# R without padding and with one scaling a level; scores per head in row halves; a block-diagonal state

**Profile.** One profiled execution on the slowest core, in us unless ns is written; L12 is line 12 of the kernel. 1 busy time (PEld: TensorE's weight loads), 2 busy tenths in 40 slices (PEclk: granted clock), 3 DMA queues, 4 the chain that ended last, 5 costly groups with the idle time before them and its releaser, 6 DMA issues. The chain is left out here.

```text
span 978.6 us, 16182 instructions
## 1 busy us (share of the span) xinstructions
PE 768.7 (79%) x4639; PEld 573.6 (59%) x4639; DVE 631.1 (64%) x2386; ACT 344.3 (35%) x711; POOL 604.9 (62%) x875
## 2 busy tenths in 40 slices
PE   3367988988898888888898661599999999999600
PEld 1044677765676666666676551377777777777500
DVE  1428999989898898989999653143344334334266
ACT  2033244454345443453444221234334333433200
POOL 6213456887788777887787766155555555555654
PEclk9768999999999999999999755799999999999955
DMA  4992000000000000000000000323322323321089
GB/s 136 358 426 96 1 2 9 18 21 15 18 22 15 20 11 23 14 23 14 17 23 15 23 23 28 93 67 78 94 67 75 100 64 83 87 74 53 29 245 269
DMA packets 75509, 69.69 MB, mean 71 GB/s; under 512 B 8878, under 2 KB 67105, under 8 KB 74418
## 3 DMA queue, kind: packets, MB, share of 16 engines
q1 hardware_dynamic: 54450, 28.48, 10.9%
q10 hardware_dynamic: 11776, 23.40, 6.2%
q0 software_dynamic: 9216, 17.07, 5.4%
HBM read 28.48 MB, written 42.53 MB: 73 GB/s over the span
## 5 line engine op out<-in xcount | busy, mean ns | idle before, releaser
L499 POOL DMA_INDIRECT back<-yo,dest x160 | 156.3, 977 | 59.6 <-issue 59.6
L635 ACT ACTIVATE hid<-bank,b_now 128x512 f32<-128x512 f32 x160 | 109.6, 687 | 178.0 <-PE bank L838 177.3
L846 PEld LDWEIGHTS bank<-w2s,hid 128*128 128x128 f32 x1280 | 149.1, 192 | 18.6 <-issue 18.6
L486 POOL DMA_INDIRECT sent<-pay,slot x128 | 133.6, 1043 | 36.2 <-issue 34.0
L846 PE MATMUL bank<-w2s,hid 128*128 128x128 f32 x1280 | 149.2, 275 | 0.0
L738 PE MATMUL scores<-R,K 128*128 128x128 f32 x896 | 130.9, 294 | 17.9 <-DVE R L989 11.6
L838 PE MATMUL bank<-gotT,w1s 128*128 128x512 f32 x320 | 144.7, 595 | 0.1
L738 PEld LDWEIGHTS scores<-R,K 128*128 128x128 f32 x896 | 117.9, 202 | 44.9 <-DVE R L989 22.5
L1110 DVE TENSOR_TENSOR yo<-bank,b_rep 128x512 f32<-128x512 f32 x40 | 27.7, 692 | 174.8 <-PE bank L846 169.4
L443 POOL TENSOR_TENSOR K<-K,total 128x256 f32<-128x256 f32 x96 | 73.0, 761 | 60.4 <-PE scores L738 60.3
L992 DVE COPY_PREDICATED A<-level_mask,scores 128x512 f32<-128x512 uint8 x112 | 99.2, 885 | 3.5
(11 more groups left out here) (184 smaller groups left out, 1444.5 us busy)
## 6 DMA issues: line engine op xcount, KB each, us to landing
sent<-hid ACTq DMA_DIRECT2D x8, 1320.0 KB, 18.5
got<-sent SPq DMA_DIRECT2D x40, 264.0 KB
back<-hid ACTq DMA_DIRECT2D x8, 1024.0 KB, 19.4
hid<-back SPq DMA_DIRECT2D x32, 256.0 KB, 4.4
x_all<-in_attn_query_dram SPq DMA_DIRECT2D x16, 256.0 KB, 2.8
out_dram<-x_all ACTq DMA_DIRECT2D x16, 256.0 KB, 4.1
back<-yo,dest POOLq DMA_INDIRECT x160
w1s<-in_ffn_w_dram SPq DMA_DIRECT2D x8, 256.0 KB, 2.8
```

The lines of the kernel that those rows point to most:

```text
L486: g.indirect_dma_start(out=sent[:, :], out_offset=bass.IndirectOffsetOnAxis(ap=slot[:, q, k:k + 1], axis=0), in_=pay[:, q, k // TOPK, :], ...
L499: g.indirect_dma_start(out=back[:, :], out_offset=bass.IndirectOffsetOnAxis(ap=dest[:, i % FT, j:j + 1], axis=0), in_=yo[:, q, j, :], in_o ...
L635: a.activation(hid[:, i % 2, f, :], bank[f][:, :], ACT.Gelu_apprx_tanh, bias=b1_now[:, half, f:f + 1]).then_inc(S["gelu_ready"], 1)
L846: last = m.matmul(bank[4 + q][:, j * C:(j + 1) * C], hid[:, q, f, j * P:(j + 1) * P], w2s[:, buf, f, :], start=(f == 0), stop=(f == FB - 1))
```

**Starting point.**

- time, median of 3: 979.62 us (979.51 to 981.43)
- span of the profiled execution: 978.6 us (its own device time is not recorded apart from the three above)
- TensorE matmul busy: 768.7 us (79%)
- VectorE busy: 631.1 us (64%)
- GpSimd busy: 604.9 us (62%)
- TensorE weight load busy: 573.6 us (59%)
- ScalarE busy: 344.3 us (35%)
- granted TensorE clock, mean: 0.910

**Task.**

```python
def step(S, inputs):                       # S: (batch, head, 64, 64)
    rt, kt, vt, wt = inputs
    kv = kt[..., :, None] * vt[..., None, :]
    y = jnp.einsum('bhi,bhij->bhj', rt, S + u[None, :, :, None] * kv)
    S = wt[..., :, None] * S + kv
    return (S, y)
...
h = _layernorm(x) * (1 + ca) + sa
x = x + ga * attention(h)                  # token-shift mixes, r, k, v, w, the scan, norm, W_o
h = _layernorm(x) * (1 + cb) + sb
x = x + gb * experts(h)                    # top 2 of 8, capacity, gelu
```

**Change tried.** R loses its head axis; a level scales it in one operation, and ScalarE writes it in one copy. A score matmul takes the 64 rows of one head, at that head's row offset of the array, and writes 64 columns into that head's PSUM bank; the two banks that took levels in turn are now one bank for each head, and a level's matmuls wait for the copy of the level before. A is laid out head first. The state keeps only its two diagonal 64 x 64 blocks: the update runs per head, and the state's share of y is one 128-column matmul a chunk, followed by one matmul of A for each head. The clearing of R is gone.

```diff
--- before.py
+++ after.py
@@ -117,7 +117,8 @@
             return ctx.enter_context(nc.semaphore(name))
 
         bank = [ctx.enter_context(nc.psum_tensor(f"bank{i}", [P, 512], F32)) for i in range(6)]
-        scores = [ctx.enter_context(nc.psum_tensor(f"scores{i}", [P, 512], F32)) for i in range(2)]
+        scores_both = ctx.enter_context(nc.psum_tensor("scores", [P, 2, 512], F32))
+        scores = [scores_both[:, i, :] for i in range(2)]
         B2, B3, B4, B5, B6, B7 = [b[:, :] for b in bank]
 
 
@@ -173,13 +174,13 @@
         d1t = sb("d1t", [LORA_D, TILE])
         rate = sb("rate", [P, TILE])
 
-        R = sb("R", [P, 2, H, TILE])
+        R = sb("R", [P, 2, TILE])
         K = sb("K", [P, 2, TILE])
         V = sb("V", [P, 2, SUB, C])
         W = sb("W", [P, 2, TILE])
         total = sb("total", [P, 2, TILE])
         ruk = sb("ruk", [P, 2, TILE])
-        A = sb("A", [P, 2, SUB, H, P])
+        A = sb("A", [P, 2, H, SUB, P])
         kt = sb("kt", [P, SUB, C])
         diag = sb("diag", [P, SUB, H])
         state = sb("state", [P, 2, SUB + 1, C])
@@ -402,7 +403,6 @@
                     h = 1 << lv
                     g.iota(half_block(lv), [[0, H * SUB], [2, P // 2 // h], [0, h]], base=0, channel_multiplier=0)
                 g.memset(A[:, :, :, :, :], 0.0)
-                g.memset(R[:, :, :, :], 0.0)
                 g.memset(state[:, :, :, :], 0.0)
                 g.memset(before[:, :, :], 0.0).then_inc(S["consts"], 1)
 
@@ -575,10 +575,7 @@
                     act.wait_ge(S["r_ready"], n + 1)
                     if isinstance(n, int) and n == 0:
                         act.wait_ge(S["consts"], 2)
-                    for hd in range(H):
-                        rs = slice(hd * HEAD, (hd + 1) * HEAD)
-                        last = a.activation(R[rs, q, hd, :], B3[rs, :], ACT.Copy)
-                    last.then_inc(S["r_sb"], 1)
+                    a.activation(R[:, q, :], B3, ACT.Copy).then_inc(S["r_sb"], 1)
                 if slot_no == 12:
 
                     act.wait_ge(S["d2_ready"], n + 1)
@@ -731,11 +728,14 @@
                     pe.wait_ge(S["r_scaled"], LEVELS * t + lv)
                     pe.wait_ge(S["k_scaled"], LEVELS * t + lv)
 
-                until(pe, S["a_copied"], LEVELS * t + lv - 1)
+                until(pe, S["a_copied"], LEVELS * t + lv)
                 for c in range(SUB):
                     cs = slice(c * P, (c + 1) * P)
-                    second = R[:, p, :, cs].rearrange("p h (n two s) -> p h n two s", two=2, s=h)[:, :, :, 1, :]
-                    last = m.matmul(scores[(lv + p) % 2][:, cs], K[:, p, cs], second, start=True, stop=True)
+                    for hd in range(H):
+                        rs = slice(hd * HEAD, (hd + 1) * HEAD)
+                        second = halves(R[rs, p, cs], h)[:, :, 1, :]
+                        last = m.matmul(scores[hd][:, c * P // 2:(c + 1) * P // 2], K[rs, p, cs], second, start=True, stop=True,
+                                        tile_position=(hd * HEAD, 0))
                 last.then_inc(S["sc_ready"], 1)
                 if lv == 0:
 
@@ -776,11 +776,11 @@
                     for c in range(SUB):
                         until(pe, S["state_ready"], SUB * t + c)
                         came_in = state[:, 0, SUB, :] if p == 1 and c == 0 else state[:, p, c, :]
+                        m.matmul(B5[:, c * C:(c + 1) * C], R[:, p, c * P:(c + 1) * P], came_in, start=True, stop=True)
                         for hd in range(H):
                             dst = B5[:, c * C + hd * HEAD:c * C + (hd + 1) * HEAD]
-                            js = slice(hd * HEAD, (hd + 1) * HEAD)
-                            m.matmul(dst, A[:, p, c, hd, :], V[:, p, c, js], start=True, stop=False)
-                            last = m.matmul(dst, R[:, p, hd, c * P:(c + 1) * P], came_in[:, js], start=False, stop=True)
+                            last = m.matmul(dst, A[:, p, hd, c, :], V[:, p, c, hd * HEAD:(hd + 1) * HEAD], start=False, stop=True,
+                                            skip_group_check=True)
                     last.then_inc(S["y_ready"], 1)
                 if slot_no == 10:
 
@@ -982,14 +982,12 @@
                     dve.wait_ge(S["ruk_ready"], t + 1)
                 else:
                     dve.wait_ge(S["total_step"], LEVELS * t + lv)
-                r2 = R[:, p, :, :].rearrange("p h (n two s) -> p h n two s", two=2, s=h)[:, :, :, 1, :]
+                r2 = halves(R[:, p, :], h)[:, :, 1, :]
                 tot = level_total(p, lv).rearrange("p (n two) -> p n two", two=2)[:, :, 0]
-                for hd in range(H):
-                    rs = slice(hd * HEAD, (hd + 1) * HEAD)
-                    last = v.tensor_tensor(r2[rs, hd, :, :], r2[rs, hd, :, :], tot[rs, :].unsqueeze(2).to_broadcast([HEAD, TILE // (2 * h), h]), ALU.mult)
-                last.then_inc(S["r_scaled"], 1)
-                second = halves(A[:, p, :, :, :].rearrange("p c h t -> p (c h t)"), h)[:, :, 1, :]
-                v.copy_predicated(second, level_mask[:, lv, :], scores[(lv + p) % 2][:, :]).then_inc(S["a_copied"], 1)
+                v.tensor_tensor(r2, r2, tot.unsqueeze(2).to_broadcast([P, TILE // (2 * h), h]), ALU.mult).then_inc(S["r_scaled"], 1)
+                second = A[:, p, :, :, :].rearrange("p h c t -> p h (c t)").rearrange("p h (n two s) -> p h n two s", two=2, s=h)[:, :, :, 1, :]
+                v.copy_predicated(second, level_mask[:, lv, :].rearrange("p (h n s) -> p h n s", h=H, s=h),
+                                  scores_both[:, :, 0:TILE // 2].rearrange("p h (n s) -> p h n s", s=h)).then_inc(S["a_copied"], 1)
 
             def tail(slot_no, t, p, b):
                 if slot_no == 3:
@@ -1000,8 +998,11 @@
                     for c in range(SUB):
                         until(dve, S["state_ready"], SUB * t + c)
                         came_in = state[:, 0, SUB, :] if p == 1 and c == 0 else state[:, p, c, :]
-                        v.scalar_tensor_tensor(out=state[:, p, c + 1, :], in0=came_in, scalar=tot[:, c:c + 1],
-                                               in1=B4[:, c * C:(c + 1) * C], op0=ALU.mult, op1=ALU.add).then_inc(S["state_ready"], 1)
+                        for hd in range(H):
+                            js = slice(hd * HEAD, (hd + 1) * HEAD)
+                            last = v.scalar_tensor_tensor(out=state[js, p, c + 1, js], in0=came_in[js, js], scalar=tot[js, c:c + 1],
+                                                          in1=B4[js, c * C + hd * HEAD:c * C + (hd + 1) * HEAD], op0=ALU.mult, op1=ALU.add)
+                        last.then_inc(S["state_ready"], 1)
                 if slot_no == 4:
                     dve.wait_ge(S["dg_ready"], t + 1)
                     v.tensor_copy(diag[:, :, :].rearrange("p c h -> p (c h)"), B7[:, 128:128 + SUB * H]).then_inc(S["dg_sb"], 1)
```

**Effect.**

| | before | after |
|---|---|---|
| time, median | 980.52 us (979.51 to 986.26) | 1023.8 us (1021.41 to 1034.56) |
| span of the profiled execution | 978.6 us | 1021.3 us (its own time 1023.0 us) |
| TensorE matmul busy | 768.7 us | 835.8 us |
| VectorE busy | 631.1 us | 587.5 us |
| GpSimd busy | 604.9 us | 596.0 us |

What follows compares the result with a forecast made beforehand. VectorE was taken as nearest to full (89.92 of 100 us), TensorE close at 88.43. Of 38 us saved on VectorE, half was taken back for the lost double buffer and GpSimd: 980 - 19 = 961 us, range 943 to 983 us.

Steps and rivals of the forecast that it cites:

- VectorE's saving: Attention loop: one R scaling a level instead of two, less a dearer state update; about 2.4 us a tile, 38 us in all.
- the 0.2 to 0.8 us allowed for: State update on VectorE: four operations of 338 ns become eight small ones, costing 0.2 to 0.8 us more a tile.
- K's unchanged scaling on GpSimd: GpSimd still scales K as before; with the lost double buffer it takes back half of the 38 us.
- Merging the state products: TensorE, state products: merging them drops eight weight loads, 0.9 us.
- The two halves overlap: Score matmuls: sixteen loads in two row halves run side by side, so a level's scores stay near 1 us.
- The rival named as strongest: Halves do not overlap: TensorE becomes the bound, some 2 us more a tile, about 1010 us; slower overall had chance 0.14.
- The lost second bank: Scores wait for the previous level's copy, mostly hidden; next tile's level 0 waits some 1.3 us; shares the 19 us taken back.
- The scores stay near 1 us, so the 64-row form costs nothing: Score matmuls in 64-row halves: expected near 1 us a level through overlap, with no other cost entered for the form.

**Why the prediction was wrong.**

The forecast was 961 us, faster with a chance of 0.82; the kernel took 1023.8 us instead of 980.5. Outright: the time is lost because the scores moved into 64-row halves with one bank each. TensorE now waits for each level's copy before the next level's scores. The wait costs time by itself, and together with the 64-row matmuls it makes the granted clock fall to its lower level (0.50) twice a tile: 17 times between 200 and 500 us, where the mean clock was 0.85 instead of 0.98.

In terms of the ratio to the kernel before, on 980.5 us: with score matmuls of full 128 rows into two banks in turn, everything else in the change brought 19 us (0.9808). Giving up the second bank of these full-row scores took 24 us (1.0056). The 64 rows on top took 38 us (1.044, the change itself). The sum is the 43 us measured. The last two shares depend on the order. With 64 rows of one head alone and two banks in turn the kernel stood at 1.0039, with one buffer at 1.05: there the rows took 23 us and the lost bank 45 us. Together they cost more than the sum of what each took alone (24 and 23 us).

Point by point:

- **VectorE's saving**, 38 us in all: the sizes held, but only half of it reached the time. R is scaled in one operation of 424 ns instead of two of 418 ns. The state update took 2.2 us instead of 1.4, the top of the 0.2 to 0.8 us allowed for. But with full-row scores and two banks, so without any new wait, the kernel gained only 19 us, to 965.1 us. That this lies 4 us from the forecast is luck: the forecast had given the other 19 us to the lost bank and to K's unchanged scaling on GpSimd, and this kernel has not lost the bank. What kept the other half from the time was not taken apart.
- **Merging the state products**, 0.9 us a tile on TensorE: held at the full clock. With full-row scores and one buffer y took 2.8 us instead of 3.7. In the changed kernel at the lower clock it took 5.0.
- **The two halves overlap**: held. Sixteen passes take 1.11 us, where eight took 1.16. The rival named as strongest, halves that run one after the other, did not come true; its 1010 us was near the result for a wrong reason. The Trainium skill, TensorEngine Tiling (Array Packing), Key Properties, says that different tiles can load and multiply in parallel; the trace agrees. It also says that a change of tiling mode drains TensorE. That fits the step from the start of a score group to the next matmul at the full clock, though no run parts a drain from other causes: 1.04 us in the changed kernel, and with full rows 0.91 to 0.99 us at six levels but 1.04 ahead of the mix product, whose matmuls take 32 rows.
- **The lost second bank**, a wait of some 1.3 us at each tile's level 0: the wait was there (1.01 us at level 0, and 0.68 us at level 2, which the forecast did not name), but its price was mis-sized. The forecast took 19 us back for it and for GpSimd together. With full rows the lost bank cost 24 us by itself, with 64 rows 45 us.
- **The scores stay near 1 us, so the 64-row form costs nothing**: this is the main miss. The form was priced by its own duration, and its effect on the clock was put at nothing without a reason. The scores did stay at 1.11 us; it was the matmuls behind them that slowed: the V product started a pair of passes every 0.43 us instead of 0.22, and the mix matmul behind y took 2.02 us instead of 1.10. With full rows and the same wait (1.11 us) the clock stayed at 1.00 in most tiles. With 64 rows of one head alone, nothing paired, and one buffer the kernel took 1031.6 us at a clock of 0.84 over 200 to 500 us. With the V product moved ahead of the level 0 scores, into the wait, the clock rose to 0.92 and 18 us came back.

The Trainium skill, TensorE: Matmul & The Clock Gate, in the section on psum-queue depth-cycling, tells of a kernel where TensorE micro-idles between matmul groups while it cycles through PSUM banks, and the clock goes back and forth. The trace agrees with that picture, for waits of 1.01 and 0.68 us. What this case adds is that waits as short as these did it twice a tile with 64-row matmuls, and seldom with 128-row ones: two tiles between 200 and 500 us, at a mean clock of 0.97.

Of the 38 us that the 64 rows took with one bank for each head, the longer step to the next matmul makes some 6 us, by an estimate from its medians (7.28 against 6.88 us a tile). The rest goes with the clock by subtraction; no run measured it alone.

Left open: why the half-row kernel with two banks kept a mean clock of 0.908 in one execution and 0.880 in another; what rule joins a wait and the rows to a fall; and whether rows of zeros weigh like missing rows. On the last: the kernel before with its second bank given up, whose R is padded with zeros, lost 110 us at a clock of 0.81, but its waits were longer too. Head-paired scores with two banks for each head were not tried.

**What to carry to other kernels.**

Row halves did the same matmuls in the same time on less of the array here, but each took a PSUM bank: count the banks first, because a lost second bank cost 24 us even with full rows, more than the whole gain of 19 us of the rest. Zero rows in the padded operand cost TensorE nothing in the score matmuls (the step to the next matmul is some 0.97 us at most levels, padded or not). Before taking such rows out, look at the granted clock beside the waits, since here it was the matmuls behind the changed ones that doubled in length. If a wait for a copy cannot be avoided, put independent full-row matmuls into it (18 us here).

**What the runs showed of the hardware.**

- With one buffer and waits of about the same length, score matmuls on 64 rows instead of 128 took the mean granted clock over 200 to 500 us from 0.97 to 0.85 (two halves side by side) or 0.84 (one half alone), with 17 falls instead of 6. With two banks, 64 rows left it at 0.98 in the profiled execution.
- With 128-row matmuls the clock fell as well where waits for the copy reached 2.0 us and R was padded with zeros (0.81, 15 falls): one later wait in a kernel whose VectorE was nearly full cost 110 us.
- A scaling of 256 elements a row costs the same on 64 partitions (418 ns) and on 128 (424 ns), and a state update of 64 x 64 costs 276 ns where 128 x 128 took 338 ns.
